# In eight scan steps GpSimd's product waits for VectorE's inserted work, and seven warming products stand ahead of the first patch transposes

## The edit

GpSimd's loop over the steps calls a new function between its wait for the scan and its copy and product. In steps 4, 7, 11 and 13 of the first chunk, and in steps 8 and 10 of the other two, it waits until VectorE has signalled the end of the named inserted work. The product itself and everything on VectorE stay as they are. In the steps of the residual (7 of the second and third chunk) nothing is added. On TensorE seven more 128x128 by 128x256 products, whose result nobody reads, are issued into PSUM bank 7 ahead of the wait for the first patches.

```diff
-        WARM = {"input weights": 10, "coarse levels": 2, "fine patches": 4, "normed rows": 7, "convolution": 2,
+        WARM = {"input weights": 10, "coarse levels": 2, "fine patches": 4, "patches": 7, "normed rows": 7, "convolution": 2,
...
+            def inserted_work(n, s):
+
+                if n == 0:
+                    if s == 4:
+                        pool.wait_ge(xn_ready, 3)
+                    elif s == 7:
+                        pool.wait_ge(conv_step, 8 * 3)
+                    elif s == 11:
+                        pool.wait_ge(split_step, 5 * 3)
+                    elif s == 13:
+                        pool.wait_ge(dtu_rdy, 3)
+                elif s == 8:
+                    pool.wait_ge(h_new, n)
+                elif s == 10:
+                    pool.wait_ge(xf_rdy, n)
+
             for at in range(STEPS):
                 if at in (1, 5, 9):
                     add_shift(at // 4)
                 pool.wait_ge(scanned, at + 1)
+                inserted_work(at // S, at % S)
                 if at < STEPS - S:
...
             interpolated(0)
+            keep_warm(WARM["patches"], 7)
             patch_transposes(0)
```

## The program it belongs to

```python
# L0_tok_ref: three patch levels of an image, a linear layer each, the coarse two interpolated
h = tokenise(x)                              # (4, 256, 192)
h = concatenate([h, txt], axis=1)            # (4, 384, 192)
# _block: a selective scan over 384 positions, D = 192 channels, 16 states
xz = layernorm(h) @ in_proj_w.T;  x_branch, z = split(xz)
u  = silu(causal_conv4(x_branch) + conv_b)
dt = softplus(u @ dt_w.T + dt_b);  Bv = u @ B_w.T;  Cv = u @ C_w.T
dA = exp(dt[..., None] * A);  dBu = dt[..., None] * Bv[:, :, None, :] * u[..., None]
state = dA_t * state + dBu_t                 # for every position
y_t   = einsum('bdn,bn->bd', state, C_t)
y = (y + D_param * u) * silu(z)
r = y @ out_w.T + layernorm(h);  h = h + layernorm(r) * ln_g + ln_b
# the expert layer: top 2 of 8 experts per token
h = h + experts(layernorm(h))
```

## The kernel as it stood

| what | value |
|---|---|
| time, median of 3 runs (lowest, highest) | 461.56 us (461.09, 464.18) |
| profiled execution: time, span | 460.29 us, 458.5 us |
| busy in the span: TensorE, VectorE, ScalarE, GpSimd | 84%, 64%, 42%, 49% |
| VectorE busy from 75 to 245 us (170 us) | 67.08 + 49.21 + 49.24 = 165.5 us |
| VectorE's waits from 75 to 240 us | 0.6 + 0.5 + 0.3 = 1.4 us |
| last three convolution steps, 512 and 524 elements, before the scan and in it | 2.33, 3.67 us |
| first STT of the split, before the scan and in it | 0.48, 1.96 us |
| four STTs of the new h, second and third chunk in the scan, last one after it | 2.83, 2.86, 1.40 us |
| four router's rows, the same | 2.62, 2.64, 1.25 us |
| TensorE's first four patch transposes: run 0 (40.5 us), run 1 (71.1 us) | 1.05, 0.60 us |
| fused tokens, eight matmuls: run 0 (45.3 us), run 1 (81.5 us) | 2.77, 1.47 us |
| one sum of states, two fp32 products: at granted clock 1.0, at 0.5 | 1.0 + 0.6, 2.1 + 1.1 us (the second overlaps the first) |

### Profiler output for the unedited kernel

How to read it: one execution, slowest core, us unless ns; L and a number is a source line. 1 busy time by engine, 2 the same in 40 slices (tenths; PEclk the granted TensorE clock), 3 DMA queues, 4 the chain that set the end, 5 groups by cost and what they waited for, 6 DMA issues and landing times.

```text
span 458.5 us, 6697 instructions
## 1 busy us (share of the span) xinstructions
PE 383.5 (84%) x2283; PEld 285.0 (62%) x2283; DVE 294.9 (64%) x478; ACT 193.4 (42%) x459; POOL 224.9 (49%) x195
## 2 busy tenths in 40 slices
PE   5896997788758977879678875989999999999980
PEld 4453754454334643536344663979999999999970
DVE  4524379999999999999998638444343434344410
ACT  1555476637714465434642021024444444444430
POOL 6778723644526643656245003145656565656431
PEclk9997898979967996999779959599999999999996
DMA  6200012432424644766554730322323323333323
GB/s 183 60 9 4 7 31 92 125 92 59 127 70 150 172 155 115 214 188 190 133 144 114 310 113 38 104 59 43 48 54 46 54 44 56 47 53 46 43 27 112
DMA packets 33383, 42.76 MB, mean 93 GB/s; under 512 B 8302, under 2 KB 23391, under 8 KB 32783
## 3 DMA queue, kind: packets, MB, share of 16 engines
q1 hardware_dynamic: 26030, 34.76, 25.8%
q0 software_dynamic: 7328, 7.71, 10.9%
HBM read 36.55 MB, written 7.08 MB: 95 GB/s over the span
## 4 chain that ended last, share of the span: by engine, by line
PE 46%; issue 18%; POOL 17%; DVE 12%; DMA 3%; ACT 2%; POOLq 0%; SPq 0%; DVEq 0%; ACTq 0%
PE ps L1020 14%; PE ps L1003 9%; POOL w_all L579 9%; POOL w_all L552 6%; PE ps L1009 6%; DVE w_all L1501 4%; PE ps L834 3%; PE ps L979 2%; DVE ps L1496 2%; PE ps L773 2%; PE ps L993 2%; PE ps L836 1%; DVE y_cm L1426 1%; POOL carry L574 1%; DVE y_cm L1454 1%
## 5 line engine op out<-in xcount | busy, mean ns | idle before, releaser
L579 POOL TENSOR_TENSOR w_all<-w_all 128x768 f32<-128x768 f32 x48 | 81.3, 1693 | 29.4 <-DVE w_all L1501 24.1
L1501 DVE TENSOR_TENSOR_SCAN w_all<-decay,ps 128x780 f32<-128x780 f32 x48 | 85.4, 1779 | 1.6
L610 POOL DMA_INDIRECT sum_dram<-u_cm,tok_row x31 | 50.2, 1618 | 60.8 <-ACT u_cm L1329 58.2
L834 PE MATMUL ps<-w_all,cst 128*128 128x512 f32 x96 | 60.5, 716 | 7.8 <-POOL w_all L579 7.5
L552 POOL DMA_INDIRECT w_all<-in_pix,gidx x42 | 45.1, 1073 | 14.9 <-issue 12.5
L1314 ACT ACTIVATE u_cm<-ps,x_cm 128x128 f32<-128x128 f32 x96 | 26.5, 376 | 54.5 <-PE ps L1009 54.5
L1496 DVE TENSOR_TENSOR ps<-dtu_cm,ps 128x768 f32<-128x768 f32 x48 | 45.5, 947 | 1.2 <-PE ps L818 0.6
L574 POOL COPY carry<-w_all 128x6 f32<-128x6 f32 x32 | 6.7, 209 | 69.7 <-DVE w_all L1501 69.7
L1225 ACT ACTIVATE decay<-dt_cm,a_neg 128x512 f32<-128x512 f32 x48 | 34.2, 712 | 15.4 <-DVE dt_cm L1458 9.8
L595 POOL DMA_INDIRECT dt_cm<-x_dram,tok_in x31 | 31.2, 1005 | 19.3 <-DVE gate_s L1666 10.1
L773 PE MATMUL ps<-cst 128*128 128x256 f32 x114 | 34.5, 461 | 5.2 <-DMA cst<-in_cst 5.2
(11 more groups left out here) (222 smaller groups left out, 722.5 us busy)
## 6 DMA issues: line engine op xcount, KB each, us to landing
w_all<-c_dram SPq DMA_DIRECT2D x48, 256.0 KB, 3.4
w_all<-c_dram SPq DMA_DIRECT2D x96, 64.0 KB, 3.5
w_all<-in_w_all SPq DMA_DIRECT2D x16, 289.0 KB, 3.9
w_all<-in_w_all SPq DMA_DIRECT2D x4, 1156.0 KB, 6.3
x_dram<-x_cm SPq DMA_DIRECT2D x3, 384.0 KB, 3.7
sum_dram<-h_tok SPq DMA_DIRECT2D x3, 384.0 KB, 3.9
out<-sum_dram SPq DMA_DIRECT2D x4, 288.0 KB, 3.6
w_all<-in_pix,gidx POOLq DMA_INDIRECT x42, 2.4
```

Source lines behind the costliest of these rows:

```text
L579: nc.gpsimd.tensor_tensor(segments(hcs[at % 2]), inner(states[at % 2]), segments(c_sb[at % RING]), ALU.mult).then_inc(hc_rdy, 1)
L610: pool.indirect_dma_start(sum_dram, bass.IndirectOffsetOnAxis(ap=tok_row[:, i:i + 1].bitcast(U32), axis=0), y_out[:, i % 2, :], None, comp ...
L834: nc.tensor.matmul(sums[:, 0:4 * P], ident, hcs[at % 2][:, 0:4 * P], start=False, stop=at % S == S - 1, skip_group_check=True)
L1501: v.tensor_tensor_scan(states[p], decay[:, at % RING, :], wide(p), 0.0, ALU.mult, ALU.add).then_inc(scanned, 1)
```

## Timing with the edit

The kernel now needs 2.8% less time.

The changed kernel took 451.9 us (median of four, 445.01 to 453.17) against 461.47 us (461.09 to 464.18): the ratio is 0.9721, with a 95% interval of 0.9653 to 0.9788. The execution profiled here took 452.54 us; a second trace of the same kernel stands among the experiments.

What follows compares the result with a forecast made beforehand. VectorE was taken to set the scan's end, as long as TensorE keeps up. Gains of 12.6 us less 2.5 us of costs gave net 10; with 3 us from warming, 13 us less: 448.5 us, range 445.5 to 453.

Steps and rivals of the forecast that it cites:

- The main cause: In the scan, GpSimd's product shuts out VectorE's inserted work; moving the product behind it saves 12.6 us.
- Free on the other side: VectorE's scan (1.78 us) and multiply reading PSUM (0.94 to 0.96) are as long with a product beside them: no cost.
- What the later sums cost: Delayed TensorE sums in the scan: 0.5 to 1 us each at normalisation and softplus, less at router's rows; 2.5 us.
- The rival: In the scan, product and sum behind inserted work cost by order itself: waits 4 to 6 us, time 450 to 452; no chance given.
- The warming: Ahead of the patches, seven TensorE products fill idle time from 36.8 us and keep the clock: about 3 us gained.
- The sum: Whole kernel: net 10 us in the scan plus 3 us from warming, 13 us less, so 448.5 us.

## Looking back

### Why the prediction was right, and where it was off

**The main cause, right.** The forecast was that a GpSimd product of 1.7 us shuts VectorE's inserted work out for as long as it runs, and that moving the product behind that work saves 12.6 us of VectorE's time. With more dummy products on TensorE, which kept its clock up in both (mean 0.99 and 0.95 in the scan), the kernel with GpSimd's eight waits took 445.9 us and the one without them 458.0: 12.1 us, all of it VectorE's busy time in the scan (281.8 against 294.0 us in all). Stage by stage the changed kernel saves 12.7 us. With GpSimd's product computed twice in those steps of the kernel before, the four operations of the new h took 4.25 us instead of 2.83; they take 1.40 alone, so at half pace they could not take over 2.8. Single instructions show the same: beside the product one normalisation of 0.38 us took 1.85, where the longest after the change took 0.47. The engines exclude each other and don't share a pace. The page SBUF — State Buffer of the Trainium skill, section "Who interferes with whom", says this of a VectorE instruction with two SBUF inputs, or in a two-port mode, against a GpSimd one that reads SBUF; the traces here agree in time for softplus steps, with two SBUF inputs (4.58 against 3.14 us), and for the normalisation, with one (4.09 against 1.25), though no trace shows in which mode the latter ran.

**Free on the other side, right.** The product was said to cost VectorE nothing beside the scan and the multiply, which have one operand in PSUM. Over 48 steps they are busy 85.4 and 45.5 us before and after.

**What the later sums cost: size and place off.** The delayed product also delays TensorE's sum of states and its next spreading of B. For VectorE's waits on that the forecast took 2.5 us, at the normalisation, the softplus and a little at the router's rows. VectorE's waits in the scan grew from 1.4 to 5.8 us in the first trace of the changed kernel and to 3.7 in the second, so the cost was 4.4 and 2.3 us, and the net in the scan 7.9 and 10.1 us instead of 10. None of it stood right behind the normalisation, and at the softplus 0.6 us, three steps later. The longest waits, 1.7, 1.2 and 1.2 us in the first trace, were in steps that no product was moved in: step 3 of the first chunk and the first steps of the later ones, where TensorE's granted clock was 0.5 after an idle stretch. At the start of the second chunk, for instance, TensorE adds the term D times u into the new sum: 2.08 + 1.06 us at that clock, where the same matmuls take 1.12 + 0.59 at the full one. The rival was that the order itself, product and sum behind the inserted work, is what costs. It falls: with the order kept and only dummy products added on TensorE, the mean clock went from 0.89 to 0.99 and the waits from 5.8 to 0.3 us. But a lower clock than before isn't the reason either: the kernel before had a mean of 0.87 and only 1.4 us of waits. What is new is that the same low clock costs VectorE more. Whether that is because its chain is 12 us shorter and leaves TensorE less room, or because the low stretches fall elsewhere, was not separated.

**The warming: this step failed.** The forecast gave the seven dummy products 3 us, on the ground that the chain ahead of the scan would run at full clock. In one series the kernel with GpSimd's waits took 449.75 us without the warming and 450.01 with it: nothing. The warming without the waits took 460.17 against 463.11 us for the kernel before; but the kernel before ran from 456.0 to 464.7 us in that series, the ratio is 1.0009 (0.9947 to 1.0072), and so a gain there can't be told from nothing, and one of some 2 us isn't excluded either.

What the low clock costs in that chain was sized right. From TensorE's first patch transpose to VectorE's first multiply of the scan it took 32.6 and 32.9 us in the two traces whose clock fell there, and 29.7 to 29.9 in five traces whose clock stayed at 1.00: 3 us. But four things stood between that and the kernel's time:

- The clock can fall later. In the changed kernel's first trace it held from 36 to 52 us and then fell to 0.54, and the same chain took 31.3 us.
- The start isn't the end. In the trace of the warming alone the clock held up to 70 us and the scan started 3.6 us earlier; but 5.3 us of waits in the scan, against 1.4, gave all of it back, the longest of them, 2.3 us, behind a stretch at clock 0.5 near 205 us.
- The loss isn't in every execution. The kernel with the product twice has no warming, and ran from 36 to 52 us at a clock of 1.00 where the trace before has 0.68. Its scan started at 69.5 us, as early as with the warming at its best. There the clock had been low sooner, at 0.50 from 28 to 32 us, so that TensorE finished its earlier work at 39.7 us instead of 36.8 and had no idle time left ahead of the patches. The windows of the two (busy us of TensorE, its weight loads, VectorE, ScalarE and GpSimd, granted clock, DMA share, GB/s; the first is the kernel before):

```profile
36.00:52.00 16.00, 12.32 (x35) 8.18 (x34) 7.51 (x19) 6.25 (x12) 12.47 (x12) 0.68 0.08 5
```

```profile
36.00:52.00 16.00, 14.10 (x69) 9.25 (x70) 9.29 (x22) 11.15 (x21) 12.56 (x12) 1.00 0.07 6
```

- And then the warming is in the way. In the trace of the changed kernel with more dummy products in the scan the clock was low early too (0.50 from 28 to 32 us). ScalarE had the patches ready at 41.0 us, but the seven warming products ran from 40.9 to 44.1, with the transposes behind them:

```profile
40.90 3.19 PE L790 MATMUL ps<-cst 128*128 128x256 f32 x14
43.93 0.60 PE L671 MATMUL ps<-cst,w_all 128*48 128x128 f32 x4
```

The scan of that trace started at 73.9 us, the latest of all. Taken together, the scan started at 73.2, 72.7 and 69.5 us in the three traces without the warming and at 72.5, 69.6, 70.7, 73.9 and 69.6 in the five with it: a mean of 71.8 against 71.3. The forecast took the one trace before for what every execution does. The Trainium skill's page TensorE: Matmul & The Clock Gate, section "What's actually happening", also says that the number of matmuls run at the low clock varies between executions of one kernel.

**The sum.** 13 us less was forecast, 448.5 us (445.5 to 453), and 451.9 against 461.5 measured, 9.6 us less. What is missing is about the size of the warming's 3 us. In the later series the two kernels took 450.0 and 463.1 us, 13.1 us apart; that this meets the forecast is luck, as the warming, 3 us of it, gave nothing beside the waits there. The executions of the changed kernel lie from 445.0 to 453.2 us. Two of its traces, 4.5 us apart, differ by 2.1 us in waits in the scan and by 1.8 us ahead of it, with VectorE's busy time within 0.6 us. That the clock makes the whole of this spread was not shown; no trace of the 445.0 us execution exists.

### What to carry to other kernels

Where a GpSimd elementwise instruction starts beside VectorE's work, compare VectorE's durations there with the same work alone: a single instruction that is longer by up to the GpSimd instruction's own length points to exclusion. Here it was won back by starting the GpSimd work beside VectorE's scan and multiply, which read PSUM and took no longer beside it; that needs a result that isn't due at once. Count what a change to the order does to TensorE's idle stretches, and read the waits from the trace afterwards. A warming block priced from one trace's low clock is worth that only if the clock is low there in most executions and stays up behind it, and it costs its own length in an execution where the engine has no idle time there (3 us here); get a second trace of the kernel before.

### What was not expected of the hardware

- Exclusion goes both ways. With two GpSimd products on end beside the softplus steps, the second took 2.29 us instead of 1.68, as a VectorE operation had got in between; in the other four stages it took 1.67 to 1.69. VectorE's stages grew by 1.3 to 1.5 us per extra product.
- Normalisation statistics read from SBUF ran beside GpSimd's product without loss: 1.11 us beside a product in the kernel before, 1.14 without one.
- The same kernel head, unchanged, ran from 36 to 52 us at a mean clock of 0.68 in one trace and of 1.00 in another, where it had been low before instead, in time in which TensorE would have waited for patches. The scan started 3.7 us earlier; 0.8 us of that was there already at the first transpose (40.5 against 39.7 us).
- Thirteen to seventeen more dummy products per chunk shortened the changed kernel by about 4 us (450.0 to 445.9), though nobody reads their results and they add 12 us or so to TensorE's busy time in the scan (140.7 to 153.2).
